# A two-layer decoder in one launch: the steps of its attention phase and of its third phase in a new order

## The chip, the cores and the metric

The kernel runs on one core of one Trainium2 chip. The metric is the device time of one execution in microseconds (us), less is better. A core has five instruction queues that run beside each other and meet only at semaphores: PE (TensorE, matrix products into the 8 PSUM banks), DVE (VectorE), ACT (ScalarE), POOL (GpSimd) and SP (SyncE, here only for DMAs). Each queue starts its instructions in the order in which they were written down.

## The reference, cut to what matters

The input x has 32 sequences of 128 tokens with 128 features. Every block normalizes its input and adds its result to it:

```python
x = x + L0_attn(layernorm(x))                 # 16 heads of 8, grouped linear layers
x = x + L0_xattn(ctx, layernorm(x), mask)     # 8 heads of 16 over a 256-wide context
x = x + L0_ffn(layernorm(x))                  # 8 experts, top 2, the second fed by the first
x = x + L1_attn(layernorm(x))                 # a state-space block: conv, softplus, exp(segment sums), gate, rms norm
x = x + L1_xattn(layernorm(x), ctx, lens)     # decayed running sum over patches, gathered per token
x = x + L1_ffn(layernorm(x))                  # 128 -> 32 -> 512 -> gelu -> 32 -> 128
```

All of it is float32, beside some products of the scores, the ranks and the masks, which are split into bfloat16 terms.

## The kernel before, in words

The program has three phases. Phase A (attention, cross attention, gate and scatter by expert) and the third phase, C (the state-space block, the patch block and the last feed-forward block), work on 8 groups g of 4 sequences. The expert phase between them works on pairs of 128-row blocks and is not touched.

In A and in C the work of a group is split into lanes, and each lane into numbered steps. On every engine a lane is a generator, and a step is what stands between two `yield`s; many steps are empty on many engines. `ordered` gives step k of lane X of group g the time g * period + t[k], sorts all steps of all groups by it, and `follow` advances the generators in that order. So the times are only a way to write an order down: no instruction waits for a time. What an engine does wait for are the `wait_ge` lines in front of its instructions, and what is behind a waiting instruction in the queue waits too. Before the change all five engines of a phase follow one list.

I write a step as lane and number, so P0 is the first step of lane P; "P0 of the next group" is the same step for g + 1.

Phase A, on PE: Q1, Q3, Q4 turn the normed input and make the products q, k, v (line 1736, 1787, 1788, 1792). S0 to S7 write the scores of 16 heads, two at a time, into one pair of banks (line 1803), and DVE takes their maxima from it (line 1247), so S1 can start only when the maximum of S0 has been read. S9 turns the maxima (line 1743), and ACT copies them to NM0 (line 1010). P0 to P7 compute the transposed scores less the maxima (line 1834) in another pair of banks, which ACT empties with exp (line 1002); P3, P5, P7 and P9 add the products with the values (lines 1755, 1758). P8 is empty on PE. P11 is the projection (line 1849). K1 and K3 are the keys and values of the context (lines 1866, 1873), and DVE writes masks and keys in its own K1 (lines 1326, 1333). L1 and L3 turn the second norm and make q1 (line 1887), L4 to L7 are the scores of the cross attention (line 1903), L9 turns their maxima (line 1743). R0 to R5 and R7 are its second half (lines 1926, 1929, 1755, 1758, 1945), G1, G3 and G4 are gate and ranks (lines 1962, 1969 to 1974), and DVE's G5 reads the ranks (its write of `run`, line 1431). The banks `one` and `two` are shared by Q, K, S9, L and G, so their steps wait for each other's copies. In particular L3 waits until NM0 of the group after it has been copied, and L9 waits until DVE's G5 has read the ranks from bank `two`.

Phase C, on PE: L5 turns the fourth norm, L6 makes dt, B and C (lines 2038, 2049), L7 and L8 the convolved x (line 2043), L9 and L10 z (line 2061). M0 turns x and multiplies B and C. M2 to M5 write the segment sums of four sequences (line 2090) into bank 2; ACT's exp empties it (line 1148), DVE multiplies by the masked products (line 1612, its steps M3 to M6), and PE's M3 to M6 multiply by x (line 2100). DVE's M7 forms Y and Yz (lines 1620, 1625), ACT's M7 squares Yz (line 1156), PE's M7 sums the squares (line 2108) and projects (line 2112), POOL's M8 takes the power (line 918) and DVE's M9 adds up X4 (line 1638). The patch block is D0 to D3: line 2121 (with DVE's cast `lf`, line 1647), 2124 (after DVE's D1: `cu` and `OH`, lines 1654 to 1662), 2129 and 2135 (after which DVE makes `sel`, line 1672). N2, N3 are norm and product of the patch block (lines 1736, 2153, 2154), after which DVE adds X5 (line 1701) and takes its statistics. N5 to N9 are the last block: turn, u1 (line 2162), V1 (line 2170, four products into two banks that ACT's gelu, line 1205, empties), u2 (line 2175), V2 (line 2181). The softplus that gives dt and dA is DVE's L12 with ACT (lines 1135 to 1137 and 1575 to 1589); it stands behind X5 on DVE. POOL multiplies dA into the triangle, one tile R per sequence (line 908, steps M1 to M4).

The first norm of phase C (statistics in DVE's L0, power in POOL's L0, ACT's L1, POOL's product `tg` in L2, DVE's sum X3 in L2, statistics again in L3) reads `fused`, which SP loads in its L0 one group ahead.

## Time and profile before

| | us |
|---|---|
| median of 3 runs | 1155.48 (1153.07 to 1155.78) |
| the profiled execution, its own time | 1158.17 |
| its span, first to last instruction | 1156.4 |
| PE busy | 867.4 (75%) |
| DVE busy | 620.0 (54%) |
| ACT busy | 461.0 (40%) |
| POOL busy | 408.2 (35%) |
| mean granted TensorE clock | 0.821 of full speed |

Phase A fills about the first 558 us of the span, the expert phase lasts to about 706, phase C to the end. An engine that is busy 75% of the span may be the bound in one phase and wait in another, so the rows below are read by phase and by period: what one group adds once the phase is in its stride.

### The profile page before, as it was taken

Reading aid. Unit: us, or ns where it says so; the run is one execution under the profiler, and the core shown is the slowest. Engines: PE = TensorE matmul, PEld = TensorE weight load, DVE = VectorE, ACT = ScalarE, POOL = GpSimd, SP = SyncE. Lnnn points to the kernel's source line nnn. Section 1 sums busy time; section 2 is a strip of 40 time slices with the busy share of each in tenths; the row PEclk is TensorE's granted clock in tenths of the full one; section 3 lists DMA queues with packets and bytes.
Section 4 is the critical chain, followed back from the end, with each engine's and each line's share of the span. In section 5 each row is a group of like instructions: output and inputs, shape, how many; then the busy total and the mean of one; then the engine's idle time right before and its main releaser. Section 6 shows DMA issues by size and latency. Waiting matters only on the chain.

```text
span 1156.4 us, 20795 instructions
## 1 busy us (share of the span) xinstructions
PE 867.4 (75%) x7280; PEld 565.4 (49%) x7280; DVE 620.0 (54%) x1935; ACT 461.0 (40%) x905; POOL 408.2 (35%) x534
## 2 busy tenths in 40 slices
PE   2365998989898989865187682787978888787875
PEld 1123565656564656554076571353644545364442
DVE  1325576777777666442778373347364653736441
ACT  2032334444344424211054352446555454654531
POOL 4783031505051313221268584223233231423310
PEclk8577989999999969866599796777878888787875
DMA  6512140413131300200443341000010110000000
GB/s 215 151 46 102 51 134 26 136 51 111 47 103 56 93 6 7 66 10 1 131 127 103 109 139 40 0 28 28 1 37 1 37 37 1 29 1 28 9 10 10
DMA packets 56087, 66.98 MB, mean 58 GB/s; under 512 B 8302, under 2 KB 48499, under 8 KB 54192
## 3 DMA queue, kind: packets, MB, share of 16 engines
q1 hardware_dynamic: 51392, 55.35, 16.1%
q0 software_dynamic: 4592, 10.30, 2.6%
q8 instruction: 60, 0.98, 0.4%
q14 instruction: 43, 0.35, 0.1%
HBM read 40.59 MB, written 26.55 MB: 58 GB/s over the span
## 4 chain that ended last, share of the span: by engine, by line
PE 57%; DVE 16%; issue 9%; POOL 7%; ACT 6%; DMA 4%; SPq 1%; POOLq 0%; ACTq 0%; DVEq 0%
PE banks L2043 5%; PE banks L1755 5%; PE banks L1758 4%; PE banks L1803 4%; PE banks L1834 3%; PE banks L2090 3%; DVE mx L1247 3%; PE banks L2108 3%; PE banks L2112 2%; POOL slots L882 2%; PE banks L1903 2%; PE banks L1736 2%; DVE AT L1269 2%; PE banks L1926 2%; POOL fused L882 2%
## 5 line engine op out<-in xcount | busy, mean ns | idle before, releaser
L731 POOL TENSOR_TENSOR norm_rstd<-norm_ve,halfneg 128x4 f32<-128x4 f32 x56 | 57.1, 1019 | 378.0 <-DVE norm_ve L1242 327.3
L1002 ACT ACTIVATE PT<-banks 128x1024 f32<-128x1024 f32 x96 | 98.2, 1023 | 206.1 <-PE banks L1834 133.0
L1247 DVE TENSOR_REDUCE mx<-banks 128x8 f32<-128x1024 f32 x96 | 117.4, 1223 | 107.5 <-PE banks L1803 69.9
L1269 DVE RECIPROCAL AT<-banks 128x256 f32<-128x256 f32 x32 | 53.8, 1724 | 44.2 <-PE banks L1758 44.2
L1736 PE MATMUL banks<-ident,norm_xn 128*128 128x128 f32 x160 | 33.4, 347 | 47.5 <-ACT norm_xn L961 47.5
L961 ACT ACTIVATE norm_xn<-X,norm_shift,norm_rstd 128x128 f32<-128x128 f32 x128 | 52.4, 481 | 39.6 <-POOL norm_shift L733 39.6
L1755 PE MATMUL banks<-PT,V 128*32 128x128 f32 x1536 | 59.7, 304 | 0.0
L2043 PE MATMUL banks<-YNT,wconv 128*128 128x512 f32 x128 | 58.2, 599 | 0.0
L750 POOL TENSOR_TENSOR xb<-Xin,WR 128x512 f32<-128x512 f32 x8 | 10.1, 1262 | 135.5 <-DVE X L1317 135.5
L1755 PEld LDWEIGHTS banks<-PT,V 128*32 128x32 f32 x1536 | 45.8, 122 | 24.4 <-issue 22.9
L2017 PE MATMUL banks<-W,HS 128*128 x320 | 46.2, 288 | 15.3 <-issue 13.5
L1087 ACT ACTIVATE HS<-banks,wt 128x128 f32<-128x128 f32 x160 | 45.6, 368 | 26.3 <-PE banks L2003 26.3
L1926 PE MATMUL banks<-QT,KT 32*128 32x128 f32 x512 | 45.3, 326 | 13.2 <-ACT PT L1002 12.5
L1758 PE MATMUL banks<-PT,block 128*32 128x512 f32 x384 | 54.9, 648 | 0.0
L1736 PEld LDWEIGHTS banks<-ident,norm_xn 128*128 128x128 f32 x160 | 24.4, 181 | 62.4 <-issue 53.4
L1803 PE MATMUL banks<-terms_even 48*128 48x128 bf16 x512 | 28.6, 239 | 33.8 <-DVE mx L1247 15.2
L1926 PEld LDWEIGHTS banks<-QT,KT 32*128 32x128 f32 x512 | 38.1, 223 | 25.3 <-ACT PT L1002 19.0
L2017 PEld LDWEIGHTS banks<-W,HS 128*128 128x128 f32 x320 | 39.1, 192 | 22.1 <-issue 21.6
L2090 PE MATMUL banks<-R,after 128*128 128x512 f32 x64 | 47.7, 838 | 0.8 <-ACT EX L1148 0.8
L908 POOL TENSOR_TENSOR R<-tri,dA 128x512 f32<-128x512 f32 x32 | 33.5, 1046 | 37.5 <-DVE dA L1589 25.2
L1803 PEld LDWEIGHTS banks<-terms_even 48*128 48x128 bf16 x512 | 16.2, 102 | 61.9 <-DVE mx L1247 21.2
L2003 PE MATMUL banks<-xgT,wt 128*128 128x128 f32 x320 | 45.8, 290 | 0.5 <-issue 0.4
(297 smaller groups left out, 2062.3 us busy)
## 6 DMA issues: line engine op xcount, KB each, us to landing
parts_out<-parts SPq DMA_DIRECT2D x16, 384.0 KB, 2.6
terms_even<-parts_out SPq DMA_DIRECT2D x16, 384.0 KB
terms_odd<-parts_out SPq DMA_DIRECT2D x16, 384.0 KB
xg<-slots SPq DMA_DIRECT2D x40, 129.0 KB
CT<-in_ctx_t SPq DMA_DIRECT2D x8, 512.0 KB, 5.1
parts_out<-parts SPq DMA_DIRECT2D x16, 256.0 KB, 2.2
C<-in_ctx SPq DMA_DIRECT2D x8, 512.0 KB, 4.0
xg<-slots SPq DMA_DIRECT2D x40, 66.0 KB
```

Of the source, the lines that this page charges most:

```text
L731: pg.tensor_tensor(N.rstd[:], N.ve[:], halfneg[:, 0:G], ALU.pow).then_inc(pool_link, 1)
L1002: ac.activation(PT[:, at // 2 % NPT, 2 * (k % 2):2 * (k % 2) + 2, :].rearrange("p j n -> p (j n)"), p_pair, ACT.Exp, scale=scale).then_inc ...
L1247: v.tensor_reduce(mx[:, :, heads].rearrange("p b h -> p h b"), s_pair.rearrange("p (h b c) -> p h b c", h=2, b=G), AX.X, ALU.max).then_inc ...
L1269: v.reciprocal(AT[:, half], heads_sum[:, half]).then_inc(vec_link, 1)
L1736: ins = nc.tensor.transpose(dst[:, cols(b)], src[:, b, 0:D], ident[:])
L1755: mm(heads_out[32 * j:32 * j + 32, cols(b)], V[:, b, j, at * i:at * i + 32], pt[:, j, cols(b)], start=i == 0 and b == 0, stop=last and b = ...
L1758: ins = mm(heads_sum[32 * j:32 * j + 32, :], ones[:, at - width * i:at - width * i + 32], pt[:, j, :], start=i == 0, stop=last, skip_group ...
L1803: ins = mm(dst[:, cols(b)], first[rows, c, cols(b)], second[rows, c, cols(b)], start=b == 0, stop=closed, skip_group_check=True)
L1926: mm(dst[:, cols(b)], KT[g % 2][strip, i, cols(b)], QT[strip, cols(b)], start=b == 0, stop=False, skip_group_check=True)
L2017: ins = mm(bank[4 + Q % 2][:, cols(k)], HS[:, Q % 2, k, c, :], w("w2")[:, bass.ds(at_expert[k] + 128 * c, 128)], start=c == 0, stop=c == E ...
L2043: ins = mm(dst, wconv[:, i, a:a + n], YNT[:, :, i:i + S], start=i == 0, stop=i == TAPS - 1)
L2090: mm(bank[2][:, :], after[:], R[:, t % 2].rearrange("u h t -> u (h t)"), start=True, stop=True).then_inc(seg_psum, 1)
```

## The change

Three things change. First, `ordered` takes a fourth argument that moves single steps of single lanes, and each engine follows its own list. Second, both tables of times are new; in A the shifts are empty, so that all five engines still share one list, in C thirty steps have a place of their own on one engine. Third, DVE gets a wait before X3, because X3 of group g + 2 is now written in the period of group g, and has two buffers: it has to wait for X4 of group g, which reads the same buffer.

```diff
+            steps += [(at + t + shifts.get((name, k), 0.0), rank, k, name, g) for k, t in enumerate(times)]
...
-ORDER_A = ordered(T_A, {
-    "Q": [-95.49, -80.82, -79.77, -79.57, -75.76, -69.14],
-    "S": [-35.11, -32.21, -31.61, -29.81, -24.35, -21.08, -18.68, -17.44, -12.18, -11.72, -7.78],
-    "P": [-6.24, -2.2, -1.08, 3.42, 8.39, 11.15, 13.93, 17.76, 18.35, 19.18, 25.19, 25.84, 27.5],
-    "K": [-5.47, 17.51, 43.74, 47.15],
-    "L": [30.6, 40.67, 42.09, 47.04, 48.14, 53.34, 53.83, 60.1, 62.98, 67.32, 69.74],
-    "R": [72.93, 75.16, 79.1, 82.38, 84.91, 87.54, 88.89, 98.21, 98.37],
-    "G": [103.14, 104.61, 105.05, 110.85, 113.93, 114.88, 132.12],
-}, {("Q", 1): -11})
+TIMES_A = {
+    "Q": [-90.29, -80.64, -78.11, -76.96, -73.7, -69.66],
+    "S": [-34.17, -31.26, -28.01, -25.55, -21.41, -18.22, -15.98, -14.97, -10.98, -8.25, -7.25],
+    "P": [-7.13, -4.05, -1.37, -0.32, 5.92, 9.84, 13.22, 18.01, 22.05, 25.4, 28.21, 29.27, 30.74],
+    "K": [1.03, 14.35, 44.79, 45.92],
+    "L": [33.03, 40.42, 41.15, 42.72, 47.07, 49.65, 50.74, 59.83, 60.4, 69.25, 70],
+    "R": [72.76, 75.76, 78.06, 82.53, 84.09, 88.81, 91.35, 98.11, 98.37],
+    "G": [98.53, 101.2, 101.85, 110.22, 115.46, 116.55, 142.86],
+}
+ORDER_A = {e: ordered(T_A, TIMES_A, {("Q", 1): -16.5}, d) for e, d in SHIFTS_A.items()}
...
-ORDER_C = ordered(T_C, {
-    "L": [-11.05, -7.06, -3.07, -1.53, 4.04, 5.05, 6.31, 10.82, 15.53, 15.77, 17.59, 19.39, 19.88],
-    "M": [20.92, 21.07, 22.68, 25.4, 28.71, 30.57, 30.87, 31.41, 34.97, 37.22],
-    "D": [21.41, 27.09, 29.6, 38.75],
-    "N": [39.28, 49.53, 51.37, 53.23, 56.62, 57.25, 63.95, 65.18, 74.26, 80.3, 121.14],
-})
+SHIFTS_C = {
+    "SP": {("L", 11): 1.14, ("M", 5): -3.6, ("M", 6): -3.93},
+    "POOL": {("L", 10): -5.72, ("M", 7): 6.22},
+    "ACT": {("D", 3): -7.12, ("L", 10): -4.66, ("L", 12): -2.32, ("M", 2): 2.35, ("M", 4): 0.81, ("M", 7): 2.51,
+           ("N", 4): 1.28},
+    "DVE": {("L", 3): -4.26, ("L", 10): -4.16, ("L", 12): -3.86, ("M", 0): 1.04, ("M", 1): 0.45, ("M", 7): 2.01,
+           ("N", 6): 4.11, ("N", 7): 3.53},
+    "PE": {("D", 0): 1.63, ("D", 1): 1.51, ("D", 3): -5.12, ("L", 9): 2.9, ("L", 11): 1.21, ("M", 3): 0.91,
+           ("M", 7): 4.56, ("N", 5): -1.61, ("N", 8): -2.53, ("N", 9): -2.05},
+}
+TIMES_C = {
+    "L": [-44.31, -29.33, -25.5, -10.35, -0.74, 5.53, 9.55, 10.39, 11.49, 12.82, 19.33, 19.27, 24.83],
+    "M": [20.67, 21.31, 21.91, 24.29, 26.37, 30.52, 30.99, 30.49, 38.73, 42.33],
+    "D": [23.68, 30.33, 32.57, 41.36],
+    "N": [42.77, 46.59, 48.03, 53.61, 56.72, 60.69, 62.32, 65.04, 69.68, 78.43, 85.77],
+}
+ORDER_C = {e: ordered(T_C, TIMES_C, {}, d) for e, d in SHIFTS_C.items()}
...
                 dve.wait_ge(x2b_ready, NG)
+                if g >= 2:
+                    dve.wait_ge(x4_ready, g - 1)
                 v.tensor_tensor(X3[g % 2][:], tg[:], X2b[:, G * g:G * g + G, :], ALU.add).then_inc(x3_ready, 1)
```

Sorted, and with the steps left out that are empty on the engine, the tables give these orders for one period in the middle of a phase (steps of the group before have -1, of the group after +1, and so on):

```
PE, phase A, before  P0 L3-1 K3-1 P1 L4-1 R7-2 P2 L5-1 P3 L6-1 G1-2 P4 L7-1 G3-2 P5 P6 G4-2 S0+1 L9-1 K1 P7 S1+1
                     S2+1 Q1+2 P9 S3+1 Q3+2 R0-1 Q4+2 R1-1 S4+1 P11 S5+1 R2-1 S6+1 R3-1 S7+1 R4-1 R5-1 S9+1 L1
PE, phase A, after   P0 K3-1 P1 L4-1 R7-2 P2 L5-1 P3 L6-1 G1-2 P4 L7-1 P5 G3-2 P6 K1 G4-2 S0+1 P7 S1+1 L9-1 Q1+2
                     S2+1 R0-1 Q3+2 S3+1 P9 R1-1 Q4+2 R2-1 S4+1 P11 S5+1 R3-1 S6+1 R4-1 S7+1 R5-1 L1 S9+1 L3
PE, phase C, before  M0 D0 M2 N5-1 M3 D1 M4 D2 N6-1 M5 M6 N7-1 M7 D3 L5+1 N8-1 L6+1 L7+1 N9-1 L8+1 L9+1 N2 L10+1 N3
PE, phase C, after   M0 M2 N5-1 M3 D0 M4 N6-1 M5 M6 N7-1 D1 D2 N8-1 M7 D3 L5+1 N9-1 L6+1 L7+1 L8+1 N2 L9+1 L10+1 N3
DVE, phase C, before M0 D0 L0+1 M3 D1 M4 D2 N6-1 M5 M6 L2+1 M7 L3+1 M8 M9 D3 N0 N8-1 L6+1 N9-1 N3 L12+1
DVE, phase C, after  M0 D0 L0+2 M3 M4 D1 M5 M6 N6-1 M7 D2 N8-1 M8 D3 M9 L2+2 N0 L6+1 N9-1 L3+2 N3 L12+1
ACT, phase C, before M2 N5-1 M3 L1+1 M4 M5 N7-1 M7 L4+1 D3 L5+1 L7+1 L8+1 N1 L9+1 N2 L10+1 L11+1 L12+1 D0+1 N4
ACT, phase C, after  M2 M3 N5-1 M4 M5 N7-1 M7 L4+1 D3 L1+2 L5+1 L7+1 L8+1 N1 L9+1 N2 L10+1 L11+1 L12+1 D0+1 N4
POOL, phase C, before M1 D0 M2 L0+1 M3 M4 L2+1 L3+1 M8 N0 N3
POOL, phase C, after  M1 M2 L3+1 D0 L0+2 M3 M4 M8 L2+2 N0 N3
```

In phase A the other engines move with PE: DVE's K1 now stands before its S0+1 and G5-2, S0 before G5; ACT's R0 and R1 before its Q3 and Q4; POOL's G0 before its K0, and its L1 before the scatter of G6. SP's order stays as it was in A; in C its load of `fused` goes one group further ahead, and the store of a result stands before the load of the patches.

## Rows read from the trace of the kernel before

**Rows 1.** The chain that ended last, shares of the span by engine (the page).
```profile
PE 57%; DVE 16%; issue 9%; POOL 7%; ACT 6%; DMA 4%; SPq 1%; POOLq 0%; ACTq 0%; DVEq 0%
```

**Rows 2.** Busy time by stretch: phase A, then C; behind POOL clock, DMA, GB/s.
```profile
300.00:400.00 100.00, 89.65 (x1170) 58.65 (x1170) 70.51 (x161) 42.59 (x67) 34.68 (x40) 0.97 0.29 86
900.00:1000.00 100.00, 82.01 (x396) 49.97 (x395) 51.93 (x189) 54.29 (x105) 30.10 (x36) 0.81 0.07 22
```

**Rows 3.** Timeline of PE, one period of phase A: start, us, line; idle before in brackets.
```profile
296.67 3.38 PE L1866 MATMUL banks<-CT,W 128*128 128x512 f32 x4
...
304.47 0.40 PE L1803 MATMUL banks<-terms_odd 48*128 48x128 bf16 x8 [1.35 <-DVE mx L1247]
...
328.28 0.40 PE L1803 MATMUL banks<-terms_odd 48*128 48x128 bf16 x8 [1.16 <-ACT NM L1010]
...
329.05 1.02 PE L1887 MATMUL banks<-XT,W 128*128 128x512 f32 x2
...
351.43 0.43 PE L1743 MATMUL banks<-ident_bf,mp 128*100 128x128 bf16 x4 [1.69 <-DVE run L1431]
351.69 1.94 PE L1866 MATMUL banks<-CT,W 128*128 128x512 f32 x4
...
358.04 0.40 PE L1803 MATMUL banks<-terms_even 48*128 48x128 bf16 x8 [1.35 <-DVE mx L1247]
358.37 0.66 PE L1736 MATMUL banks<-ident,norm_xn 128*128 128x128 f32 x4
```

**Rows 4.** Timeline of DVE in the same period: the maximum of one pair of scores.
```profile
358.51 1.23 DVE L1247 TENSOR_REDUCE mx<-banks 128x8 f32<-128x1024 f32 x1 [0.52 <-PE banks L1803]
```

**Rows 5.** SP's issue of the term loads, and the stretch in which the DMAs end.
```profile
320.78 3.01 SPq L517 DMA_DIRECT2D terms_even<-parts_out  x4
...
340.00:342.00 2.00, 1.00 0.17 51
```

**Rows 6.** Timelines of one period of phase C, of POOL, PE and DVE.
```profile
888.72 1.26 POOL L947 TENSOR_TENSOR X5b<-X,WR 128x512 f32<-128x512 f32 x1
...
890.31 1.04 POOL L908 TENSOR_TENSOR R<-tri,dA 128x512 f32<-128x512 f32 x1 [0.32 <-DVE dA L1589]
...
892.28 0.59 PE L2121 MATMUL banks<-lf,tri 128*128 128x4 f32 x2 [5.26 <-DVE lf L1647]
...
898.68 1.13 PE L2124 MATMUL banks<-cu,decay 128*128 128x512 f32 x2 [0.77 <-DVE cu L1654]
...
899.13 1.89 DVE L1662 TENSOR_SCALAR OH<-iota_row,bi 128x128 bf16<-128x128 f32 x4
```

**Rows 7.** The chain that ended last in that period: start, us, what.
```profile
888.88 1.15 DVE dt L1587
...
896.72 1.91 DVE cu L1654 x4
...
906.41 1.11 PE banks L2170 x4
...
910.56 0.63 ACT terms_even L1156
...
911.24 3.67 PE banks L2108 x16
914.90 3.62 PE banks L2112 x16
...
919.80 1.50 PE banks L2175 x8
```

**Rows 8.** Stretches of 2 us at the end of that period; PEclk is third from the end.
```profile
910.00:912.00 2.00, 0.77 (x4) 0.75 (x4) 0.51 (x6) 1.70 (x4) 1.21 (x2) 0.64 0.00 0
...
920.00:922.00 2.00, 2.00 (x15) 0.77 (x7) 1.89 (x13) 1.71 (x2) 0.00 (x0) 0.80 0.00 0
```

**Rows 9.** The chain at the program's end, where N7 and N8 run at the low clock.
```profile
1144.78 2.65 PE banks L2170 x4
1147.42 2.71 PE banks L2175 x8
```

More of the change, by code:

```diff
@@ L74, with ordered @@
 CW_N = TAPS * (DI + 64)
[L77 removed]
+def ordered(period, lanes, moved={}, shifts={}):
     steps = []
@@ L82, in ordered @@
             at = g * period + moved.get((name, g), 0.0)
-            steps += [(at + t, rank, k, name, g) for k, t in enumerate(times)]
+            steps += [(at + t + shifts.get((name, k), 0.0), rank, k, name, g) for k, t in enumerate(times)]
     return [(name, g) for _, _, _, name, g in sorted(steps)]
 T_A = 50.0
-ORDER_A = ordered(T_A, {
[8 rows of a table removed]
+SHIFTS_A = {
+    "SP": {},
+    "POOL": {},
+    "ACT": {},
+    "DVE": {},
+    "PE": {},
+}
+TIMES_A = {
[7 rows of a table added]
+}
+ORDER_A = {e: ordered(T_A, TIMES_A, {("Q", 1): -16.5}, d) for e, d in SHIFTS_A.items()}
 def first_units(order, lanes):
@@ L1210, in n_lane @@
                 yield
-            follow(ORDER_C, {"L": l_lane, "M": m_lane, "D": d_lane, "N": n_lane})
+            follow(ORDER_C["ACT"], {"L": l_lane, "M": m_lane, "D": d_lane, "N": n_lane})
         @block.vector
```

26 lines of the change are left out of this document (13 added, 13 removed).

## The prediction

> **What bounds the kernel now.** I read the chain of waits first: PE carries 57% of it, DVE 16% [rows 1]. Then the busy times by stretch. In a middle stretch of phase A PE is busy 89.65 of 100 us at a granted clock of 0.97, in phase C 82.01 of 100 at 0.81 [rows 2]. So A is nearly full of matrix work, with small holes; C has larger holes and, because of them, runs a good part of its work at the lower of TensorE's two clocks, 1.2 against 2.4 GHz. Then the timelines of one period each.
>
> In A a period runs from S2 at 304.47 to S2 at 358.04, 53.6 us [rows 3]. Three waits in it are bound by order and not by work: PE waits 1.69 us ahead of L9 for DVE's `run` (G5), 1.35 us ahead of S2 for the maximum of S1 (1.23 us [rows 4]), and 1.16 us ahead of P0 for ACT's NM0 [rows 3]. In some periods K1, which follows the first of these waits, takes 3.38 us and not 1.94: it falls into the low clock [rows 3].
>
> In C I take as zero the end of dt at 890.03 (888.88 + 1.15 [rows 7]); from there to the same point of the next group it is about 51 us. PE stands still for 5.26 us ahead of D0 [rows 6], since X5, its statistics and the softplus lie one behind the other on DVE. Then come M and N5 to N7, with short waits for ACT and DVE, and PE's M7 starts at 911.24, 21.2 after zero. It takes 3.67 + 3.62 us [rows 7] at the low clock: the clock is on its way down in 910 to 912 (0.64) and on its way up in 920 to 922 (0.80) [rows 8]. Behind M7 PE is full until N3 ends.
>
> **The change part by part: phase A.** No instruction is added or removed; DVE's new wait is met long before (X4 of group g ends before X3 of g + 2 is reached in the queue), so it costs nothing, and without that cover it would cost only what DVE then stands for.
>
> From P0 to S2 the old order needs 358.04 - 328.28 = 29.8 us [rows 3]. In the new one L3 has left this stretch. It ran from 329.05 to about 329.9, 0.86 us (its 1.02 less the overlap with what follows) [rows 3]. The 1.69 us ahead of L9 go as well: K1, G4, S0, P7 and S1 now run while DVE comes to `run`. But DVE's K1 and S0 now stand ahead of G5, so something comes back: counting DVE's queue through (G3, split of L8, K1, maximum of S0, G5, maximum of S1), L9 still waits about 0.4 us and S2 about 1.0 us of its former 1.35, with Q1 (0.66 long, 0.55 when packed [rows 3]) already done inside. That makes about 27.9 us: 1.9 gained, of which the wait of L9 is the largest piece.
>
> From S2 to P0 it is 328.28 - 304.47 = 23.8 us [rows 3]. Q1 leaves (0.55), L3 comes in (0.86). S9 now runs behind L1, while ACT copies what L1 turned. L3 then starts where P0 did, since both wait for NM0. R0 to R3 stand one place earlier among the S steps, so each S step has a longer cover for the maximum of the one before it. Against that, S7 waits about 1 us, because DVE's statistics of L0 lie between the maxima of S5 and S6. I count 22.3 us: 1.5 gained.
>
> Together that is 3.4 us, and in every other period another 1.4 us where K1 is no longer at the low clock (3.38 against 1.94 [rows 3]). Bounds: the gain is 0 if each filled hole opens again in front of the next step, which nothing in the rows excludes, and 4.2 (1.69 + 1.35 + 1.16 [rows 3]) plus 0.7 for the clock if all three vanish. My count has no slack for semaphores and for queues on POOL (its K0 now stands behind G0), so I take 3.0 in each of the six full periods: 18 us. The loads of the terms are not late: they are issued by 323.8 and have landed by about 342 [rows 5], S0 of that group comes at about 349, and the change shortens this distance by some 1.3 us only.
>
> **Phase C.** Counted from zero as above.
> - D0 no longer stands ahead of M2. M2 needs R (890.31 + 1.04 = 891.35) and not the cast behind the masked products, which ended the wait at 892.28; D0 itself took 0.59 [rows 6]. M2 starts at 1.3 and not at 2.8: 1.5 earlier.
> - DVE's D1 (`cu` 1.91 [rows 7], three small ones 0.6, `OH` 1.89 [rows 6], 4.4 in all) moves from between M's first and second product to between the second and third. The third is ready at about 13.2, the fourth at 13.9, and PE's M6 ends at about 14.7, against 906.41, that is 16.4 [rows 7]. So 1.7 are gained, but PE stands for about 2.4 us ahead of M's third product.
> - N7 starts with it, 1.7 earlier. Its four products and gelus took from 906.41 to the square at 910.56, 4.15 us [rows 7]. D1 (0.96, its 1.13 packed [rows 6]), D2 (0.25) and N8 (1.5 [rows 7]) now stand between N7 and M7: 14.7 + 3.6 + 0.96 + 0.25 + 1.5 = 21.0. M7 starts where it started before (21.2), but three steps are behind it now. D1 and D2 have only changed sides of the same stretch, N8 has left the full stretch behind M7: 1.5 gained.
> - N9 takes N8's place as cover for the copy between L5 and L6 and leaves the place between L7 and L8. It costs the same at either, and up to 0.7 more at the low clock.
> - `sel` now stands ahead of X4 on DVE, and X3 of the group after next between X4 and its statistics: 0.74 + 0.68 us more before DVE takes dt's input. PE has N9 and L6 in the meantime, so I put it at 0 to 0.3. If PE ran through L6 at the high clock all along, it would cost 0.7.
> - The first norm a group earlier fills idle DVE, ACT and POOL time; only in group 0 it delays the first YNT copy, by about 0.8 us once.
>
> Sum: 1.5 - 0.3 = 1.2 us a period, eight periods less the 0.8 at the start: 9 us.
>
> DVE and POOL hold each other up: dt takes 1.15 us for 16 columns [rows 7] and ends at 890.03, just after POOL's sum (888.72 + 1.26 [rows 6]). R of the third sequence now meets M's second product, at most 1.04 us [rows 6] for one of the two, and I count 0.8 of it in the times above. The Trainium skill ("SBUF — State Buffer") calls the port pair of these two engines an exclusive lock for a DVE instruction with two SBUF inputs; by it the whole 1.04 us would be paid, 0.2 us a period more, and the trace agrees as far as dt's row shows.
>
> **The sum.** 18 + 9 = 27 us. The profiled execution took 1158.17 us (span 1156.4), 2.7 above the median; from it I come to 1131, from the median of 1155.5 to 1128.5. I forecast 1128.
>
> **The rivals.**
> (1) The clock stays high through M7. For it: PE has 2.7 us more of dense work in front of M7, and N8 leaves no gap. Then M7 takes half of 7.29 us, D3 and L5 halve too, and 4 us a period are gained beyond the sum: 1128 - 30 = about 1098. Against it: line 2112 took 3.4 to 3.6 us in each of the eight groups, though they differ in what stood ahead (rows 7 show one of the eight). Chance 0.15.
> (2) The clock falls earlier. PE's new stand of 2.4 us ahead of M's third product, followed by M's and N7's short products with waits between them, is worse than what preceded the fall at 910 to 912 (0.77 busy of 2 [rows 8]). N7 and N8 then cost 2.65 for two products and 2.71 [rows 9], against 1.11 and 1.50 [rows 7], and D1 0.96 more: 1.5 + 1.2 + 1.0 = 3.7 a period, less the 1.2 gained and some 0.7 of quicker recovery behind. That is 1.8 lost a period, 15 in all, and with A's 18 it gives 1152. Chance 0.20, of which half lies within 0.3% of the old time or above.
> (3) Slower: the same fall of the clock in C (15 us lost), and in A the holes open again, because DVE's K1 and S0 ahead of G5 keep `run` and with it L9, the copy NM1 and R0 late. Each microsecond a period by which L9 and R0 come later than I count takes 6 us; from 3.0 us a period on A's gain is gone. At 4 it is 1155.5 + 15 + 6 = 1177, at 3 it is 1170. Chance 0.08.
> (4) A's order doesn't matter, since DVE's queue sets its period, and C gives its 9 us: 1147. Chance 0.10.
>
> The TensorE page of the Trainium skill ("TensorE: Matmul & The Clock Gate", "Part 1: The HAM clock gate") says that the default is the throttled state and that activity releases it. By it rivals 1 and 2 are one question, asked of PE's activity before M7; the trace agrees in that the clock rises only where PE has been full.
>
> **How the numbers follow.** The forecast's case (between 1115 and 1142) has 0.47, the rivals the rest. 1128 is its middle. The range for 8 in 10 takes in rival 4 and most of 2 above and part of the way to rival 1 below: 1104 to 1153. A measurement here tells about 0.3% from no change (3.5 us). Faster: 0.47 + 0.15 + 0.10 + half of rival 2 = 0.82; same 0.08; slower 0.10.
>
> **What would show it.** Right: in A the wait of PE on `run` ahead of L9 is under 0.6 us, L3 stands ahead of P0, the period is near 50.5 us. In C PE's wait ahead of M2 is near 3.8 us, a new wait on DVE's M of about 2.4 us stands ahead of its third product, N8 (line 2175) comes before M7 (line 2108), and M7 still takes over 7 us. Wrong: M7 at 3.7 us (rival 1); N7 at over 5 us between its first product and M7's square (rival 2); a period in A of 53 us or more (rivals 3 and 4).

## The result, and the profile after

| | before | after |
|---|---|---|
| median | 1155.63 (1153.07 to 1157.77, 4 runs) | 1093.01 (1090.76 to 1096.73, 4 runs) |
| profiled execution, its own time (span) | 1158.17 (1156.4) | 1096.73 (1095.0) |
| PE busy | 867.4 | 838.7 |
| mean granted clock | 0.821 | 0.847 |

The ratio is 0.9462, 95% interval 0.943 to 0.9495: 62 us faster. The forecast was 1128 with a range from 1104, so the time lies outside it: the direction and most places were right, the sizes were not. Ratios take fast executions alone, which leaves out one (e16's fourth, 1141.3 us, over 1.5% above the fastest of its kernel).

In the kernel after, line numbers are 20 higher up to DVE's X3 and 22 higher behind it (L1803 is L1825, L2108 is L2130). PE's share in the chain of waits fell from 57% [rows 1]:

```profile
PE 52%; DVE 16%; issue 12%; POOL 9%; ACT 5%; DMA 5%; SPq 1%; POOLq 0%; DVEq 0%; ACTq 0%
```

Where the 61.4 us between the two spans went can be read off the starts of single rows. The first L6 of phase C (line 2038) starts at 723.91 before and at 692.46 after: 31.5 us are gained by then. From there to the first M7 it is 37.3 against 35.0 (2.3 gained), over the seven periods from M7 to M7 350.8 against 325.8 (25.0), and from the last M7 to the end 44.3 against 41.8 (2.6). So all that lies ahead of C gave 31.5 and C 29.9.

**Phase A.** PE's timeline of one period after, to set beside [rows 3] (start, length, line, and in brackets the idle time before it and what ended it):

```profile
279.50 1.88 PE L1888 MATMUL banks<-CT,W 128*128 128x512 f32 x4
...
285.32 0.42 PE L1765 MATMUL banks<-ident_bf,mp 128*100 128x128 bf16 x4 [0.45 <-DVE run L1451]
...
287.12 0.40 PE L1825 MATMUL banks<-terms_odd 48*128 48x128 bf16 x8 [0.93 <-DVE mx L1267]
...
304.51 0.40 PE L1825 MATMUL banks<-terms_odd 48*128 48x128 bf16 x8 [1.11 <-DVE mx L1267]
...
308.67 1.10 PE L1909 MATMUL banks<-XT,W 128*128 128x512 f32 x2 [0.72 <-ACT XT L1057]
...
329.61 1.88 PE L1888 MATMUL banks<-CT,W 128*128 128x512 f32 x4
```

K1 (L1888) now stands ahead of L9, whose wait on `run` is 0.45 us and not 1.69. S2 waits 0.93 and not 1.35, a later S step 1.11 (L1825 at 304.51), L3 (L1909) stands ahead of P0 and waits 0.72 for the turned norm. All eight K1 take 1.88 us; before, four of the eight took 3.3 to 3.6. A stretch of 100 us shows the rest, beside [rows 2]:

```profile
250.00:350.00 100.00, 92.25 (x1244) 59.77 (x1244) 76.81 (x207) 45.02 (x70) 35.66 (x43) 1.00 0.30 89
```

PE is busy 92.25 where it was 89.65, and the granted clock is 1.00 where it was 0.97.

**Phase C.** PE's timeline from the first segment sum to M7, in the period whose dt ends at 940.60 (939.46 + 1.14), the zero of the counts below:

```profile
941.97 2.08 PE L2112 MATMUL banks<-R,after 128*128 128x512 f32 x2 [4.37 <-POOL R L928]
...
952.16 0.66 PE L2122 MATMUL banks<-M,xdt 128*64 128x128 f32 x8 [0.45 <-DVE M L1634]
953.13 0.66 PE L2122 MATMUL banks<-M,xdt 128*64 128x128 f32 x8 [0.30 <-DVE M L1634]
953.73 1.13 PE L2192 MATMUL banks<-Pt,V1w 32*128 32x512 f32 x4
955.62 1.70 PE L2192 MATMUL banks<-Pt,V1w 32*128 32x512 f32 x4 [0.77 <-ACT terms_even L1225]
957.25 1.23 PE L2146 MATMUL banks<-cu,decay 128*128 128x512 f32 x2
958.28 0.29 PE L2151 MATMUL banks<-ones_c,OH 128*128 128x1 bf16 x4
958.50 1.93 PE L2197 MATMUL banks<-terms_even,W 128*32 128x512 f32 x8
960.36 3.57 PE L2130 MATMUL banks<-ones_f,terms_even 128*128 128x1 f32 x16
963.80 3.76 PE L2134 MATMUL banks<-woutn,Yz 128*128 128x128 f32 x16
```

M2 starts at 1.4 after zero, M's third product at 11.6, N7 at 13.1, M7 at 19.8. M7 (L2130 and L2134) runs at the low clock here, 3.57 + 3.76 us. Two groups earlier the same rows are

```profile
866.12 1.95 PE L2130 MATMUL banks<-ones_f,terms_even 128*128 128x1 f32 x16
867.93 2.03 PE L2134 MATMUL banks<-woutn,Yz 128*128 128x128 f32 x16
```

and so it is in four of the eight groups: M7 at 2.4 GHz, half as long. In a fifth, the first, only its first half is (2.51 us), the second takes 3.47; it is counted as high here and below. The granted clock in the 2 us from 869 on, behind the start at 867.93, is 1.00, against 0.64 and 0.80 in [rows 8]:

```profile
869.00:871.00 2.00, 2.00 (x22) 1.00 0.00 0
```

A period in which M7 runs at the high clock takes 45.4 us in the mean (four of them), one with M7 at the low clock 48.1 (three), and before, where M7 is low in all eight groups, 50.1. If the low periods are taken for what the order gives by itself, that is 7 x 2.0 = 14 us, and 4 x 2.7 = 11 by the clock. The split is an estimate: other steps change their clock too.

### The profile page after: what moved, and what is told of

It is laid out like the page before. It is cut to its first block, busy times and chain, and to the rows that moved or that the text cites. A ratio compares the mean times of both kernels' runs of the same rounds, so it can differ in the third digit from the quotient of the medians.

```text
span 1095.0 us, 20795 instructions
## 1 busy us (share of the span) xinstructions
PE 838.7 (77%) x7280; PEld 543.5 (50%) x7280; DVE 613.8 (56%) x1935; ACT 462.2 (42%) x905; POOL 410.8 (38%) x534
## 4 chain that ended last, share of the span: by engine, by line
PE 52%; DVE 16%; issue 12%; POOL 9%; ACT 5%; DMA 5%; SPq 1%; POOLq 0%; DVEq 0%; ACTq 0%
PE banks L2065 5%; PE banks L1777 4%; PE banks L1948 3%; PE banks L2112 3%; PE banks L1825 3%; PE banks L1780 3%; DVE mx L1267 3%; PE banks L1856 3%; PE banks L1925 3%; POOL fused L902 2%; PE banks L2192 2%; PE banks L1758 2%; PE banks L2134 2%; PE banks L2130 2%; POOL slots L902 2%
## 5 line engine op out<-in xcount | busy, mean ns | idle before, releaser
L2112 PE MATMUL banks<-R,after 128*128 128x512 f32 x64 | 48.0, 842 | 38.2 <-POOL R L928 37.3
L1758 PEld LDWEIGHTS banks<-ident,norm_xn 128*128 128x128 f32 x160 | 23.4, 174 | 75.2 <-issue 53.3
L2039 PE MATMUL banks<-W,HS 128*128 x320 | 46.7, 290 | 14.7 <-issue 12.7
L1777 PE MATMUL banks<-PT,V 128*32 128x128 f32 x1536 | 55.5, 289 | 0.0
L1780 PE MATMUL banks<-PT,block 128*32 128x512 f32 x384 | 52.7, 622 | 0.0
L1777 PEld LDWEIGHTS banks<-PT,V 128*32 128x32 f32 x1536 | 41.8, 115 | 16.9 <-issue 14.5
L938 POOL TENSOR_TENSOR yr<-yse,halfneg 128x4 f32<-128x4 f32 x8 | 8.1, 1007 | 111.3 <-DVE yse L1652 111.3
L1948 PE MATMUL banks<-QT,KT 32*128 32x128 f32 x512 | 43.2, 314 | 8.2 <-ACT PT L1022 6.9
L1825 PE MATMUL banks<-terms_even 48*128 48x128 bf16 x512 | 28.1, 236 | 27.0 <-DVE mx L1267 15.6
L2015 PE MATMUL banks<-ident,xg 128*128 128x128 f32 x80 | 17.0, 298 | 39.6 <-DMA xg<-slots 25.6
L1948 PEld LDWEIGHTS banks<-QT,KT 32*128 32x128 f32 x512 | 36.3, 213 | 21.5 <-ACT PT L1022 12.6
```

What stands on the lines that cost most here:

```text
L1758: ins = nc.tensor.transpose(dst[:, cols(b)], src[:, b, 0:D], ident[:])
L1777: mm(heads_out[32 * j:32 * j + 32, cols(b)], V[:, b, j, at * i:at * i + 32], pt[:, j, cols(b)], start=i == 0 and b == 0, stop=last and b = ...
L1780: ins = mm(heads_sum[32 * j:32 * j + 32, :], ones[:, at - width * i:at - width * i + 32], pt[:, j, :], start=i == 0, stop=last, skip_group ...
L1825: ins = mm(dst[:, cols(b)], first[rows, c, cols(b)], second[rows, c, cols(b)], start=b == 0, stop=closed, skip_group_check=True)
L1948: mm(dst[:, cols(b)], KT[g % 2][strip, i, cols(b)], QT[strip, cols(b)], start=b == 0, stop=False, skip_group_check=True)
L2039: ins = mm(bank[4 + Q % 2][:, cols(k)], HS[:, Q % 2, k, c, :], w("w2")[:, bass.ds(at_expert[k] + 128 * c, 128)], start=c == 0, stop=c == E ...
```

## The experiments

All kernels differ from the kernel after by what their diff shows, except where another base is named; none leaves out any computation. A number in a diff is a step's place in the tables. What each brought, in the order of the ratio to the kernel before (period: mean of seven from M7 to M7; high: groups of eight with M7's first half at the high clock, by the 16 matmuls of L2130, 1.9 to 2.6 us in all against over 3.4; both from each run's one profile). The kernels ran on several chips, on which the kernel before took 1158.0 to 1160.1 us and not 1155.6, so a time is compared by its ratio:

| kernel | median us | ratio [95%] | period | high |
|---|---|---|---|---|
| e13, e12 and DVE's L0 | 1092.5 | 0.9426 [0.9384, 0.9468] | 46.0 | 5 |
| e17, X5b behind `tg` | 1092.0 | 0.9426 [0.9395, 0.9457] | 44.9 | 6 |
| e12, POOL's L0 behind R | 1090.9 | 0.9428 [0.9385, 0.9471] | 46.1 | 6 |
| e15, after again | 1094.1 | 0.9446 [0.9418, 0.9474] | 46.5 | 5 |
| e3, sel behind X4 | 1095.9 | 0.9456 [0.9405, 0.9507] | 46.3 | 5 |
| after | 1093.0 | 0.9462 [0.943, 0.9495] | 46.5 | 5 |
| e6, L3 back | 1098.6 | 0.9494 [0.945, 0.9539] | 45.8 | 6 |
| e18, e12 and e3 together | 1102.1 | 0.9507 [0.9466, 0.9548] | 47.6 | 3 |
| e14, e12 and e17 together | 1101.9 | 0.9512 [0.9471, 0.9554] | 47.3 | 1 |
| e4, N8 back | 1109.2 | 0.9545 [0.9471, 0.9618] | 47.8 | 1 |
| e7, R0 to R3 back | 1116.7 | 0.9625 [0.9558, 0.9691] | 47.5 | 5 |
| e11, D0 to D2 back | 1118.9 | 0.9649 [0.9606, 0.9692] | 51.0 | 1 |
| e5, K1 back | 1119.5 | 0.965 [0.9596, 0.9704] | 47.2 | 4 |
| e10, new A, old C, early norm | 1123.5 | 0.9678 [0.9618, 0.9737] | 49.5 | 0 |
| e2, norm of C back | 1125.8 | 0.971 [0.9645, 0.9775] | 50.3 | 1 |
| e16, old A, new C | 1128.2 | 0.9714 [0.9657, 0.977] | 46.9 | 4 |
| e1, new A, old C | 1130.6 | 0.9778 [0.9736, 0.982] | 50.1 | 0 |
| e8, POOL busy beside `cu` | 1154.8 | 0.9965 [0.9936, 0.9993] | 54.2 | 0 |
| before | 1155.6 | 1 | 50.1 | 0 |

Prices below are differences of ratios times 1156 us.

**The two phases alone (e1, e16).** e1 is the kernel after with the old table of phase C for all engines and without DVE's new wait; e16 has the old table of A.

```diff
e1:  -ORDER_C = {e: ordered(T_C, TIMES_C, {}, d) for e, d in SHIFTS_C.items()}
     +ORDER_C = one list from the old table, for all engines
e16: -TIMES_A = {...}, {("Q", 1): -16.5}
     +TIMES_A = the old table, {("Q", 1): -11}
```

> Phase A with the new order, phase C with the old one. Theory 1 (the two phases add up, and A gives more than half): the start of phase C comes 34 us earlier and C takes what it took, so 1155.6 - 34 = about 1122. Rival (the gain in A is bought by nothing but the earlier landing of the first term loads, 3.9 us, and the rest by C): 1140 or more. If the phases depend on one another (the clock, the DMAs), the time lies between: 1130.

> The kernel before in phase A (old table, old place of the first group's Q), the kernel after in phase C. Theory: the two phases add up: 1155.6 + (1093.0 - 1130.6) = 1118. Rival: part of what the new A brings is that C starts in another state, and it is below 1110 or above 1126.

e1 keeps 26 us of the gain and e16 33; 0.9778 x 0.9714 = 0.9498, just above what the kernel after shows (0.943 to 0.9495). Within what these runs can tell the phases add up. e1's median, 1130.6, is the value between its two lines, 8 us above its theory; e16's ratio stands for 1123 on the first chip, between its theory (1118) and the upper line of its rival (1126). In the profiles it is plainer: C starts at 686.4 to 694.1 us in the fourteen profiles with this A, and at 719.3 and 723.9 in the two with the old one. e1's seven periods of C are those of the kernel before to 0.1 us each (sum 350.8), so a new A alone changes nothing in the old C. The new C is less steady: from its first L6 to the end it takes 402.5 us in the kernel after and 407.2 in e16.

**What in A (e5, e6, e7).**

```diff
e5: -    "K": [1.03, 14.35, ...], "L": [..., 60.4, 69.25, 70], "G": [..., 110.22, 115.46, 116.55, ...]
    +    "K": [1.03, 17.51, ...], "L": [..., 60.4, 67.32, 70], "G": [..., 110.22, 113.93, 114.88, ...]
e6: -    "L": [33.03, 40.42, 41.15, 42.72, 47.07, ...]
    +    "L": [33.03, 40.42, 41.15, 43.0, 47.07, ...]
e7: -    "R": [72.76, 75.76, 78.06, 82.53, 84.09, 88.81, ...]
    +    "R": [75.5, 77.0, 83.0, 84.5, 86.0, 88.81, ...]
```

> The kernel after, with four steps of phase A back where they stood: PE's K1 behind L9, L9 ahead of P7 and S1, DVE's K1 behind S0, DVE's G5 ahead of S0; L3 and R0 to R3 keep their new places. Theory: the largest piece of A's gain is the wait of L9 for `run` (1.69 us) and the clock of K1 that follows it (3.38 against 1.94 in every other period). Then the wait comes back in seven periods and K1's in about three: 7 x 1.7 + 3 x 1.4 = 16 us, 1109. Rival: L3 and the R steps carry A's gain, and DVE's queue reaches `run` no later than PE needs it: 1093 to 1096.

> The kernel after, with PE's L3 behind P0 of the next group again, as before; all else of phase A new. K1 in its old place cost 26 us and R0 to R3 in theirs 23, each beside its own price, since both brought back waits or K1's low clock. Theory: L3's place is a detail, it costs at most the 0.72 us wait for `XT` that stands ahead of it now: 7 x 0.3 = 2 us, 1091 to 1098. Rival: every one of the three is needed, A's gain stands or falls with all of them together, and L3 alone brings the period to 51.5 us or more and the time to 1105 or more.

> The kernel after, with R0 to R3 one to two places later again on PE and ACT, as they stood before (R0 behind P9, R1 behind Q4, R2 behind S5, R3 behind S6). Theory: their earlier places give each S step a longer cover for DVE's maximum of the one before, 1.0 to 1.5 us a period: 7 x 1.2 = 8 us, 1101. Rival: the S steps are set by DVE's queue alone, so it is the same, 1091 to 1096.

K1's place costs 22 us, more than either line of its expectation. PE's timeline of e5 shows two holes and a price of the clock:

```profile
290.04 3.73 PE L1888 MATMUL banks<-CT,W 128*128 128x512 f32 x4
...
342.24 0.20 PE L1991 MATMUL banks<-oh,tri_bf 128*128 128x64 bf16 x1 [1.03 <-DVE oh L1436]
...
344.06 0.67 PE L1765 MATMUL banks<-ident_bf,mp 128*100 128x128 bf16 x4 [0.90 <-DVE run L1451]
344.52 3.73 PE L1888 MATMUL banks<-CT,W 128*128 128x512 f32 x4
```

The wait on `run` (0.90) is not all: PE now also comes 1.03 us too early to G4, which needs DVE's `oh`, since K1 no longer stands between G3 and G4; and K1 behind these two holes takes 3.73 us. From this K1 back to the one before it are 54.5 us; the mean of five is 53.9, in the kernel after 50.5. R0 to R3 cost 19 us. In e7's steady periods that is 1.2 us each (51.3 against 50.1), more at the end of the phase, where the last two K1 stand 59.9 us apart and not 54.6, and where ten of the last twelve products of R's scores (L1948) take 2.08 us and not 1.16, against five in the kernel after.

Not all of either price is A's. C starts 16 us later than in the kernel after in both (708.7 and 708.8 against 692.5), and then C, whose steps are the same, takes 6 us more (409 against 402.5) with other groups at the high clock. Some 2 us of the 16 lie ahead of the first K1 in both. So e5's theory (16 us) fits what A lost, and e7's (8) was about half of it; neither had C's share. The single prices, 22 and 19, come to more than A's whole gain of 26 to 29 (e1, and the kernel after against e16), which that share explains in part; that each move undoes what the other needs is possible and not shown. L3 alone (e6, 4 us, the intervals overlap) can't be told from nothing.

**What in C (e2, e10, e11, e4, e3).** e10 is e1 with the early norm and DVE's wait; its table is the old one but for

```diff
e10: -    "L": [-11.05, -7.06, -3.07, -1.53, 4.04, ...]
     +    "L": [-44.3, -29.24, -29.1, -21.5, 4.04, ...]
e2:  -    "L": [-44.31, -29.33, -25.5, -10.35, ...]   "DVE": {("L", 3): -4.26, ...}
     +    "L": [-11.0, -7.2, -2.8, -1.0, ...]         "DVE": {...}
e11: -    "PE": {("D", 0): 1.63, ("D", 1): 1.51, ...}
     +    "PE": {("D", 0): -1.88, ("D", 1): -4.53, ("D", 2): -6.12, ...}, "DVE": {("D", 1): -4.53, ("D", 2): -6.12, ...}
e4:  -    "PE": {..., ("N", 8): -2.53, ("N", 9): -2.05}
     +    "PE": {..., ("N", 8): 4.82, ("N", 9): 0.57}, "DVE": {..., ("N", 8): 7.32}
e3:  +    "DVE": {("D", 3): 1.05, ...}
```

> The changed kernel, but with the first norm of phase C (lane L, steps 0 to 3, on DVE, ACT and POOL) back in its old place, one group later. Theory 1 (the early norm takes POOL's tg away from beside DVE's cu and OH, which in some periods of the kernel before took 1.91 and 1.89 us instead of 1.13 and 0.87): OH takes 1.9 us again in about half of the periods, the masked products of M and with them M7 come 1 us later there, and some M7 fall back to the low clock: 1099 to 1108. Rival (the early norm fills idle time and nothing else): 1091 to 1095.

> Phase A in its new order, phase C in its old order on all engines except that the first norm (L0 to L3, and SP's load for it) is made one group earlier, at the places that it has in the kernel after. Theory: the early norm carries C's gain, since putting it back took all of it; then C's periods are near 46.5 us and not 50.1, and it is 1130.6 - 25 = 1106, and below 1115 in any case. Rival: the early norm is needed but not enough, and the gain comes from PE's order (D0, D1, D2 behind M's products, N8 ahead of M7), which the late norm only spoiled: 1125 to 1133.

> The kernel after, with D0, D1 and D2 of phase C back where they stood on PE and DVE: D0 ahead of M2, `cu` and `OH` between M's first and second product, PE's D1 and D2 around M4; the early norm and N8 keep their new places. Theory: PE's short products between M and M7 are what lets the clock fall, and with D1 and D2 gone from there M7 may even start earlier, but DVE's 4 us block delays M's second product, so C's period goes from 46.5 to about 49: 1093 + 7 x 2.5 = 1110. Rival: only the early norm and N8 matter, 1090 to 1098.

> The changed kernel with N8 behind L5 and N9 between L7 and L8 again, on PE and on DVE. Theory 1 (N8 ahead of M7 keeps PE full and with it the clock high through M7 in four of eight periods, each worth 3.5 to 4 us): all M7 take 3.6 us for each part, 1105 to 1112. Rival (the clock is decided by the 2 us by which the products of M come earlier, and N8 costs the same in either place): 1091 to 1096, M7 high in four periods as now.

> The changed kernel with DVE's sel (D3) behind X4 (M9) again. Theory 1 (sel and the early X3 stand between X4 and dt's input, and PE waits 0.88 us ahead of line 2065 wherever M7 ran at the high clock): the wait shrinks by about 0.7 us in four of eight periods, 1089 to 1091. Rival (PE waits for sel just as well, in L6): no change, 1093, or 0.5 us a period more.

Both lines of e2's expectation were too low. With the norm late the new order's period is 50.3, as long as before, and 29 us are lost. With the norm early the old order gains 0.6 us a period and its M7 is low in all groups. e10's ratio stands for 1118 on the first chip, between its theory (below 1115) and its rival (1125 to 1133). D0 to D2 in their old places cost 22 us with everything else new, where 17 were expected: their period of 51.0 is longer than before the change. Against e1, which has the same A, the early norm alone brings 12 us by the ratios, the new order without it 8, both together 36; from the first L6 to the end the four take 428.3, 432.2, 402.5 and, e1, 432.5 us. So neither part alone brings C's gain. A timeline of e2, rows of DVE, POOL and PE in the period whose dt ends at 912.16 (911.03 + 1.13), shows why:

```profile
919.94 2.92 DVE L1676 SCALAR_TENSOR_TENSOR cu<-C,cr,gb 128x128 f32<-128x128 f32 x4
921.17 1.28 POOL L913 TENSOR_TENSOR tg<-norm_xn,WR 128x512 f32<-128x512 f32 x1 [0.26 <-ACT norm_xn L981]
...
924.90 1.26 PE L2122 MATMUL banks<-M,xdt 128*64 128x128 f32 x16 [1.73 <-DVE M L1634]
925.37 0.68 DVE L1578 TENSOR_TENSOR X<-tg,X2b 128x512 f32<-128x512 f32 x1
...
926.70 1.13 PE L2192 MATMUL banks<-Pt,V1w 32*128 32x512 f32 x4 [0.55 <-DVE Pt L1732]
...
928.61 2.50 PE L2192 MATMUL banks<-Pt,V1w 32*128 32x512 f32 x4 [0.77 <-ACT terms_even L1225]
931.03 2.08 PE L2146 MATMUL banks<-cu,decay 128*128 128x512 f32 x2
...
933.12 1.93 PE L2197 MATMUL banks<-terms_even,W 128*32 128x512 f32 x8
934.98 3.58 PE L2130 MATMUL banks<-ones_f,terms_even 128*128 128x1 f32 x16
```

In the new order DVE makes `cu` late, just when POOL makes the late norm's `tg` (L913), right behind a product R. `cu` takes 2.92 us (2.9 to 3.7 in seven groups; 1.91 in most groups of the kernel after, where R alone stands beside it), PE waits 1.73 us ahead of M's third product and, with X3 (L1578) in DVE's queue ahead of `Pt`, 0.55 ahead of N7. The granted clock falls at 929.4 us, in N7's second pair, and all that follows is slow: N7's second pair 2.50, D1 2.08, N8 1.93, M7 3.58. M7 starts 22.8 us after zero, and not 19.8. This is the prediction's second rival, in the kernel from which the early norm is missing. N8 ahead of M7 is worth 10 us by the ratios, though the intervals overlap (from 0.9471 against up to 0.9495): with N8 back behind it (e4) M7 is low in seven groups of eight. That is one profile, of an execution of 1110.6 us; another execution of e4 took 1094.8 at a mean granted clock of 0.859, so N8's place does not decide the clock by itself. `sel` ahead of X4 costs nothing, e3's rival.

**POOL beside DVE (e8, e12, e13).**

```diff
e8:  (POOL's M lane, behind the fourth R)
     +for _ in range(3): pg.tensor_tensor(spare[:], X2b[:, 0:G, :], over_g(wr("beta")), ALU.add) ...
e12: +"POOL": {("L", 0): 3.0, ...}
e13: +"POOL": {("L", 0): 3.0, ...}, "DVE": {("L", 0): 8.84, ...}
```

> The kernel after, with three more sums of 128x512 on POOL behind the fourth R of each group, into a spare tile, so that POOL is busy some 3.5 us longer while DVE makes `cu` and `OH`. Nothing of what is computed changes. Theory: the C part of the gain needs DVE's `OH` at 0.87 us, which it has in all eight groups after and in five before, and that needs a quiet POOL: OH goes to 1.9 us, N7, D1 and N8 fall into the low clock, M7 comes 1 to 3 us later and takes 7.2 us: 8 to 30 us more, 1101 to 1123. Rival: DVE and POOL don't hold each other up here, OH stays at 0.87, and it is 1093 to 1096.

> The kernel after, with POOL's step L0 of the early norm (1.02 + 0.20 us) moved from ahead of the third R to behind the fourth. In the kernel after, groups 6 and 7 have no such step, their third R comes at 3.6 us after zero and not at 6.1, their `cu` takes 1.13 and not 1.91, M7's first half takes 2.2 and not 3.6, and their period is 44.4 and not 47. Theory: POOL's step makes the difference: all eight groups are like the last two, 6 x 2 = 12 us less, 1081. Rival: it is what else those two groups lack (DVE's statistics, ACT's norm behind M7, `tg` and X3), and it is 1089 to 1096.

> As the run before it, and DVE's step L0 of the early norm (statistics, 1.9 us with its small ones) moved from ahead of M's first product to behind DVE's M7, where DVE stands idle for 2 us. Theory: nothing is earlier by it, since M's first product waits for ACT's EX behind it (0.30 us) anyway: same as the run before, within 3 us. Rival: DVE's statistics are in the way of `Gm`, `lf` or M, and it gains another 3 to 8 us: 1073 to 1078.

e8 was expected to slow `OH` and to end at 1123 at most. `OH` stays at 0.87 us, and the whole delay falls on `cu`. A timeline of e8, DVE's `cu`, the three sums of POOL beside it, and PE's third product of M behind it; then, out of the same rows, the first and the last of the four instructions of `cu`, each with the one of POOL beside it:

```profile
875.02 5.08 DVE L1683 SCALAR_TENSOR_TENSOR cu<-C,cr,gb 128x128 f32<-128x128 f32 x4
875.96 3.99 POOL L935 TENSOR_TENSOR spare<-X2b,WR 128x512 f32<-128x512 f32 x3
...
882.13 1.98 PE L2129 MATMUL banks<-M,xdt 128*64 128x128 f32 x16 [3.65 <-DVE M L1641]
...
874.51 1.49 POOL L929 TENSOR_TENSOR R<-tri,dA 128x512 f32<-128x512 f32 x1
875.02 1.12 DVE L1683 SCALAR_TENSOR_TENSOR cu<-C,cr,gb 128x128 f32<-128x128 f32 x1
...
878.68 1.42 DVE L1683 SCALAR_TENSOR_TENSOR cu<-C,cr,gb 128x128 f32<-128x128 f32 x1
878.69 1.26 POOL L935 TENSOR_TENSOR spare<-X2b,WR 128x512 f32<-128x512 f32 x1
```

An instruction of `cu` takes 0.34 us when POOL is quiet. Here the first ends 0.14 us behind POOL's R (876.14 against 876.00), the last 0.15 behind POOL's third sum (880.10 against 879.95), and the two between them 0.14 and 0.15 behind the first and the second. So each of the four stands until the one instruction of POOL beside it is done, and DVE gets in between two of POOL's; it does not wait for POOL's whole queue. The Trainium skill ("SBUF — State Buffer", "Who interferes with whom") says that a DVE instruction with two inputs from SBUF contends with a GpSimd one that reads SBUF, and calls the port pair that they share an exclusive lock. The trace agrees, to 0.15 us in each of the four. Nothing that is computed changed, and 58 us are gone.

`OH` has one tile and one column from SBUF as inputs, and it was held up as well, in the kernel before, in the period of [rows 6]. Its last instruction takes 1.29 us beside POOL's `tg`, and 0.28 otherwise:

```profile
899.57 1.37 POOL L893 TENSOR_TENSOR tg<-norm_xn,WR 128x512 f32<-128x512 f32 x1 [1.09 <-ACT norm_xn L961]
899.73 1.29 DVE L1662 TENSOR_SCALAR OH<-iota_row,bi 128x128 bf16<-128x128 f32 x1
```

e12 takes 1.2 us of POOL's work from ahead of the third R; `cu` is 1.13 in all eight groups (1.91 in five of the first six after, 2.69 in the other), and M7 is high in six. But its mean period is 46.1, near the 46.5 of the kernel after, where its theory had 44.4 for every group; its median is 2 us lower, and the intervals overlap. By its time the rival's line holds, what POOL did there was no more than a part. e13's second move changes nothing more, as expected.

**The clock (e14, e15, e17, e18).** e14 and e17 move POOL's X5b behind `tg` of the next period, e14 on top of e12; e18 is e12 with e3.

```diff
e14, e17 (POOL's N lane)
                 inverse_std(N6, g)
+                for _ in range(6):
+                    yield
                 ...
                 pg.tensor_tensor(X5b[:], X5[:], over_g(wr("bff2")), ALU.add).then_inc(xb_added, 1)
and in the table: +"POOL": {("N", 9): -1.85, ...}   (e14 also ("L", 0): 3.0)
```

> The run with POOL's L0 behind the fourth R (median 1090.9), and POOL's sum X5b (1.27 us) taken from beside DVE's dt to behind `tg` of the next period, where POOL has time and DVE needs X5b only 5 us later. DVE's dt takes 1.14 us for 16 columns in every group before and after, each time while X5b runs, against 0.17 for its neighbours of 16 columns. Theory: X5b holds DVE up; dt goes to about 0.2, the first R and M2 come 0.95 us earlier, PE's wait of 4.37 us goes to 3.4, and with less standing the clock holds in more of the groups: 8 x 0.95 = 8 us less, and up to 10 more from the clock: 1083, between 1073 and 1086. Rival: dt is long for a reason of its own (it waits for R's reads of the buffer, or is slow as an instruction): it stays at 1.14 and the time at 1088 to 1095.

> The kernel after, unchanged, for a second profile and for times on the same chip as the run before it. Theory: which of the eight groups keep the high clock through M7 isn't set by the order of the steps but by how the chip's clock falls in with them, so the pattern (first halves 2.5 3.6 2.0 2.0 3.6 3.6 2.2 2.2 in the first profile) comes out another one, with three to six groups high, the periods 43.5 to 46 where it is high and 47.5 to 48.5 where it is low, and the time 1088 to 1098. Rival: the pattern is that of the program, and comes again.

> The kernel after with X5b behind `tg` alone, POOL's L0 back ahead of the third R. With both moved, DVE's dt took 0.17 us and PE's wait ahead of M2 3.41, as expected, but M7's first half took 3.6 us in seven groups of eight, and the time was 1101.9. Theory: it is X5b's move that takes the high clock from M7, because the 0.95 us that it saves ahead of M2 shift M2 to N8 against the clock's rise and fall: M7 is low in six groups or more here too, 1098 to 1108. Rival: it was the two moves together, and with X5b's alone half of the groups are high and each is 0.95 us shorter: 1083 to 1090.

> The kernel after with the two moves that changed nothing that could be told alone: POOL's L0 behind the fourth R, and DVE's sel behind X4. Theory: the structure of a period is the same in each to within 0.5 us, so only the number of groups with M7 at the high clock matters, and that comes out between four and seven: 1084 to 1096, and the periods again fall in two heaps, near 44.5 where M7's first half takes 2.2 us or less and near 48 where it takes over 3.4. Rival: sel ahead of X4 costs 0.3 to 0.7 us a period once POOL is out of the way: 1083 to 1087.

e14's first half came out as expected. Its timeline, DVE's dt and PE's M2, N7 and D1:

```profile
940.06 0.17 DVE L1611 TENSOR_TENSOR dt<-dtl,dtm 128x16 f32<-128x16 f32 x1
...
941.62 2.07 PE L2114 MATMUL banks<-R,after 128*128 128x512 f32 x2 [3.42 <-POOL R L928]
...
954.23 2.65 PE L2194 MATMUL banks<-Pt,V1w 32*128 32x512 f32 x4 [0.77 <-ACT terms_even L1227]
956.81 2.07 PE L2148 MATMUL banks<-cu,decay 128*128 128x512 f32 x2
```

dt takes 0.17 us and not 1.14, and PE waits 3.42 us ahead of M2 and not 4.37. But the clock fell earlier, at 954.9 us and not at 958.1 as in the period of the kernel after shown above: N7's second pair (954.23) takes 2.65 and D1 2.07, against 1.70 and 1.23, M7 is low in seven groups of eight, and the median is 1101.9: 6 us slower than the kernel after by the ratios, outside both of its lines. So the structural gain was real (its low periods take 47.6 us against 48.1) and the clock took more than it gave. A slow D1 does not by itself mean a slow M7, though: in e12 D1 takes 2.0 to 2.1 us in five groups, and M7 is high in three of them. With X5b moved alone (e17) every kind of period is 1.3 us shorter than in the kernel after (44.1 against 45.4 with M7 high, 46.8 against 48.1 with it low), M7 is high in six groups, so its rival holds and its theory falls, that X5b's move by itself takes the high clock from M7. The profiled execution was the fastest of all (1086.58), and the median is 1092.0. That is lower than the kernel after by the ratio, 0.9426 against 0.9462 and 0.9446, but with intervals that overlap: e17 beats the kernel before without doubt, and the kernel after perhaps.

e15 went against its expectation. A second profile of the same kernel, on another execution, has the same three low groups, the second, the fifth and the sixth, and the same seven periods to 0.1 us. But e5, e6, e7 and e16, which leave phase C as it is and change only A, each have another pattern. Two profiles are not many, and they do not make it a rule that one kernel always has one pattern: e4's 1094.8 us at a mean granted clock of 0.859 stand beside its others of 1109 to 1111 at 0.835 to 0.841, and e16's 1119.4 at 0.845 beside 1128.2 and 1129.8 at 0.839 and 0.833.

e18's expectation was a miss: two moves that each left the time alone (e12, e3) gave 1102.1 together and not 1096 at most, with three groups high where four to seven were expected. Nor did its periods fall in two heaps: those with M7 high are 48.0 and 45.8, those with it low 46.9 to 48.6.

## Why the prediction was right and wrong, step by step

| step of the prediction | forecast | measured |
|---|---|---|
| A: wait on `run` ahead of L9 | 0.4 | 0.45 |
| A: wait ahead of S2 | 1.0 | 0.93 |
| A: new period | about 50.5 | 50.5 (mean of five) |
| A: gain per period, number of periods | 3.0, six | 4.3, five, and 4.3 in the two outer ones together |
| A: what L3 waits for, ahead of P0 | NM0 | ACT's XT, 0.72 |
| ahead of C in all | 18 | 31.5 (3.9 of it ahead of the first K1) |
| C: M2 after zero; PE's wait ahead of it | 1.3; 3.8 | 1.4; 4.37 |
| C: M's third product ready, PE's wait | 13.2, 2.4 | 11.6, 0.45 |
| C: N7 starts | 14.7 | 13.1 |
| C: from N7 to M7 | 6.3 | 6.7 |
| C: M7 starts | 21.0 | 19.8 (19.0 in the period from 803.57) |
| C: M7's length | over 7 | 7.3 in three groups, about 4 in four, 6.0 in the first |
| C: early norm | nothing, as it fills idle time | without it C takes 432.2 us and not 402.5 (e2) |
| C in all | 9 | 29.9 |

**What held.** The places: which wait shrinks, what stands ahead of what, where N8 goes and what M7 then starts behind, that A gets no new wait on a load and that DVE's new wait on X4 costs nothing (X3 stands twice in C, 9.0 us in all, both times for POOL's `tg`). L3 is the exception: it waits for the copy of what L1 turned, not for NM0.

**A: the term was read against the wrong base.** The count of the new period was right. The old one was taken as 53.6 us, from S2 to S2 in [rows 3], and that stretch leaves out the K1 at 296.67 that took 3.38 us. From K1 to K1 the same period is 351.69 - 296.67 = 55.0, and the mean of the five from 131.81 to 405.96 is 54.8. The clock's part of this, 1.4 us in every other period, was counted in the prediction and then dropped with the "slack for semaphores". And the new order holds the high clock through K1 in all eight groups; e5 shows K1 at 3.4 to 3.7 us in five of eight when two waits (1.03 and 0.90 us in the rows above) stand ahead of it. The sum took six periods; A also gained 0.8 and 3.5 in the two outer ones and 1.7 behind the last K1. The 3.9 us ahead of the first K1 lie already ahead of the first S step (43.18 before, 39.30 after), which waits for the first load of the terms; in e15's profile of the same kernel that step starts at 42.66 and phase C at 689.99 all the same, so they need not be counted to the change.

**C: DVE's D1 was sized from the worst group.** 4.4 us (`cu` 1.91, `OH` 1.89) came from [rows 6, 7]; in the kernel before `OH` takes 0.87 in five of the eight groups and `cu` 1.13 in as many. One period had been read for a block whose length depends on what POOL does beside it, and e8 and e2 show by how much `cu` may vary (1.13 to 5.08). The prediction also counted 0.8 us for R beside M's second product. That product takes 0.76 us in the period shown; it is the first instruction of `cu` that meets R, and the 1.91 had that in it already. After, `OH` takes 0.87 in all groups, D1 is 3.4 us in this period, and PE stands 0.45 us and not 2.4 ahead of M's third product. The third product is ready 1.6 us earlier than counted, M7 comes 1.2 earlier. The low periods gained 2.0 us each, where 1.2 were counted.

**C: the early norm was costed at nothing.** It is off the path, but it sets what POOL does while DVE makes `cu`; with the norm late, `cu` takes 2.92 us, and C is no shorter than in the old order (e2). The step asked whether it delays anything where it goes to; it did not ask what would be beside D1 if it had stayed.

**The clock.** The forecast kept M7 at the low clock with 0.15 for the other case, because M7 was low in all eight groups before. Rival 1 came true in four groups of eight and in half of a fifth, at 2.7 us a period (4 were counted). The stand of 2.4 us, on which rival 2 rested, was 0.45. Rival 2's mechanism is what e2 shows, and by less than its price: N7's second pair and D1 are slow there (N8 takes 1.93, as in five groups of the kernel after), but the period is 50.3 us against 50.1 before, 0.2 lost and not 1.8.

Rival 1's condition, denser work of PE ahead of M7, agrees with e2 and e4 and not with e14, where PE waits 0.95 us less ahead of M2 than in e12 and M7 is low in seven groups. The Trainium skill ("TensorE: Matmul & The Clock Gate", "Part 1: The HAM clock gate") says that the default state is the throttled one and that activity releases the throttle. By that rule rivals 1 and 2 are one question; e2 and e4 agree, but e14 shows that less waiting in a period does not by itself keep the clock high at M7. So some 11 of the 62 us came by a clock for which the prediction had a chance of 0.15, and which no run here explains in full.

Rivals 3 and 4 fell: A's period is 50.5, not 53 or more.

What stays open: why exactly groups 2, 5 and 6 are low in the kernel after. No run tells which part of the history of PE decides it. It was the same in two profiles of that kernel, and small moves (e14, e18) or a changed A switch several groups at once.
